# Turning the next stage's fields directly behind a group of sums, from stage 8 on

### What does this kernel compute?

```python
e = jnp.stack([tbl_f[ids[:, f]] for f in range(32)], axis=1)     # 512 x 32 x 64
p, q = e[:, ROW], e[:, COL]                                      # the 496 pairs
kp = jnp.einsum('bpj,ipj->bpi', p, kernel)
z = jnp.sum(kp * q, axis=-1)                                     # 512 x 496
h = jnp.concatenate([z, dense_ctx], axis=1)                      # 512 x 512
h = jnp.maximum(h @ W_top1 + b_top1, 0.0)
h = jnp.maximum(h @ W_top2 + b_top2, 0.0)
y = h @ W_top3
```

### What was edited?

`steps()` places the fields of the next stage otherwise from stage 8 on: at the latest place between eight and three steps ahead of the stage's end that lies directly behind a group of sums. Where no such place is found, it stays three steps ahead. The places of the sums are worked out in a function of their own, `sums_after`, which `build` now calls too.

```diff
+TURN_AT_SUMS = 8
+TURN_AHEAD = 8
...
         if l < STAGES - 1:
-            stage.insert(max(0, len(stage) - FIELDS_AHEAD), ("fields", l + 1))
+            at = max(0, len(stage) - FIELDS_AHEAD)
+            if l >= TURN_AT_SUMS:
+
+                sums_end = [i + 1 - len(order) for i in sums_after(order + stage)]
+                at = max([i for i in sums_end if len(stage) - TURN_AHEAD <= i <= at], default=at)
+            stage.insert(at, ("fields", l + 1))
         order += stage
     return order
+
+
+def sums_after(order):
+
+    steps_of_tiles = [i for i, step in enumerate(order) for _ in range(tiles_of(step))]
+    after = {}
+    for g in range(len(steps_of_tiles) // GROUP):
+        after.setdefault(steps_of_tiles[GROUP * (g + 1) - 1] + LAG, []).append(g)
+    return after
...
-    groups_after = {}
-    for g in range(GROUPS):
-        groups_after.setdefault(step_of_tile[GROUP * (g + 1) - 1] + LAG, []).append(g)
+    groups_after = sums_after(order)
```

### What does the profiler show before the change?

How to read it: one execution, slowest core, us unless ns; L and a number is a source line. 1 busy time by engine, 2 the same in 40 slices (tenths; PEclk the granted TensorE clock), 3 DMA queues, 4 the chain that set the end, 5 groups by cost and what they waited for, 6 DMA issues and landing times.

```text
span 229.0 us, 4108 instructions
## 1 busy us (share of the span) xinstructions
PE 210.2 (92%) x1272; PEld 90.0 (39%) x1272; DVE 165.5 (72%) x171; ACT 132.2 (58%) x935; POOL 103.8 (45%) x110
## 2 busy tenths in 40 slices
PE   0489888698999999999999999999999999999995
PEld 0135432223444443433333443444335433443473
DVE  1599545475988879878798788988898789850043
ACT  2011322202499995866863679999999977931110
POOL 1778777777777777777777774000000000000000
DMA  5999999411111111111111111000000000000000
GB/s 147 233 298 392 403 393 356 104 25 27 29 28 29 23 33 26 25 29 27 29 26 29 29 24 26 1 1 0 3 1 0 1 3 0 0 3 0 0 0 0
DMA packets 8956, 16.05 MB, mean 70 GB/s; under 512 B 3066, under 2 KB 3706, under 8 KB 8936
## 3 DMA queue, kind: packets, MB, share of 16 engines
q1 hardware_dynamic: 5334, 12.32, 16.5%
q0 software_dynamic: 3328, 3.41, 7.6%
q10 hardware_dynamic: 274, 0.07, 0.1%
HBM read 15.80 MB, written 0.00 MB: 69 GB/s over the span
## 4 chain that ended last, share of the span: by engine, by line
PE 63%; POOL 25%; issue 8%; DMA 3%; DVE 0%; DVEq 0%
PE slot L493 27%; PE z_ps L524 15%; POOL kept L318 14%; POOL gathered L318 11%; PE slot L502 9%; PE slot L540 6%; PE slot L574 3%; DMA ids_sb<-ids 2%; PE f_ps L480 2%; DMA gathered<-tbl,ids_sb 1%; PE slot L509 1%; PE f_ps L551 0%; DVE slot L438 0%; DVE early L440 0%; DVEq L170 0%
## 5 line engine op out<-in xcount | busy, mean ns | idle before, releaser
L417 DVE TENSOR_TENSOR prod<-slot,e_pair 128x1024 f32<-128x1024 f32 x92 | 108.5, 1216 | 30.7 <-PE slot L493 30.7
L337 ACT ACTIVATE prod<-prod 128x64 f32<-128x64 f32 x448 | 107.2, 241 | 23.5 <-DVE prod L412 23.2
L493 PE MATMUL slot<-e_pair,k_sb 64*128 64x512 f32 x368 | 93.2, 615 | 0.0
L337 ACT ACTIVATION_READ_ACCUMULATOR prod<-prod 128x1 f32 x448 | 83.7, 187 | 0.0
L318 POOL DMA_INDIRECT gathered<-tbl,ids_sb x72 | 71.1, 988 | 26.3 <-issue 21.6
L493 PEld LDWEIGHTS slot<-e_pair,k_sb 64*128 64x128 f32 x368 | 31.6, 185 | 44.9 <-DVE prod L417 20.0
L524 PE MATMUL z_ps<-prod,select 128*32 128x512 f32 x384 | 46.2, 598 | 0.0
L318 POOL DMA_INDIRECT kept<-tbl,ids_sb x32 | 32.0, 1001 | 9.8 <-issue 9.8
L412 DVE TENSOR_TENSOR prod<-slot,kept 128x1024 f32<-128x1024 f32 x28 | 34.0, 1215 | 3.3 <-PE slot L502 3.3
L348 ACT COPY e_pair<-f_ps 128x512 f32<-128x512 f32 x16 | 9.2, 576 | 44.6 <-PE f_ps L462 23.5
L502 PE MATMUL slot<-k_sb,e_pair 64*128 64x256 f32 x224 | 29.7, 383 | 0.0
(11 more groups left out here) (30 smaller groups left out, 58.1 us busy)
## 6 DMA issues: line engine op xcount, KB each, us to landing
early<-tbl SPq DMA_DIRECT2D x6, 240.0 KB
gathered<-tbl,ids_sb POOLq DMA_INDIRECT x72, 2.4
early<-w SPq DMA_DIRECT2D x1, 1024.0 KB, 9.0
k_sb<-k_pairs SPq DMA_DIRECT2D x1, 960.0 KB, 22.1
k_sb<-k_pairs SPq DMA_DIRECT2D x1, 896.0 KB, 21.7
k_sb<-k_pairs SPq DMA_DIRECT2D x1, 832.0 KB, 20.0
early<-small_ids SPq DMA_DIRECT2D x3, 256.0 KB
k_sb<-k_pairs SPq DMA_DIRECT2D x2, 384.0 KB, 10.5
```

Source lines behind the costliest of these rows:

```text
L337: last = nc.scalar.activation(rows[:, c, j, p, :], rows[:, c, j, p, :], ACT.Copy, accum_out=z_rows[:, 2 * q + j, at:at + 1])
L417: nc.vector.tensor_tensor(to.rearrange("p (f b) -> p f b", f=2), ps[:].rearrange("p (f b) -> p f b", f=2), other, ALU.mult).then_inc(mults ...
L493: last = nc.tensor.matmul(ps[:, f * B:(f + 1) * B], k_sb[rows, n, :], e_pair[rows, l, :], start=True, stop=True)
```

### How fast was the old version?

| what | before |
|---|---|
| time, median of 3 runs (lowest to highest) | 230.16 us (230.1 to 230.68) |
| the profiled execution: its own time, and its span | 230.94 us, 229.0 us |
| TensorE matmuls (PE) | 210.2 us busy, 92% of the span |
| VectorE (DVE) | 165.5 us, 72% |
| ScalarE (ACT) | 132.2 us, 58% |
| GpSimd (POOL) | 103.8 us, 45% |
| chain that ended last | PE 63%, POOL 25%, issue 8%, DMA 3% |

### Faster or slower?

Run time went up by 2.4%.

The changed kernel takes 236.22 us (median of 6 runs, 235.09 to 236.67) against 230.26 us for the kernel before in the same comparison. The ratio is 1.024, with a 95% interval of 1.0206 to 1.0274: slower. The profiled execution took 236.57 us, with a span of 234.5 us.

What follows compares the result with a forecast made beforehand. The prediction took the time as the moment stage 9's fields are turned, set by its last gather, plus TensorE's work behind it: 230.16 + 3.8 - 1.0, less some 0.3, gives 232.7 us, range 231.5 to 233.9.

Steps and rivals of the forecast that it cites:

- the gather sets the moment of the turn: End of stage 8: stage 9's last gather, landing at 82.28 us, not TensorE, decides when stage 9's fields are turned.
- the kernel gets slower: Whole kernel: slower by over 0.3%, given a chance of 0.87.
- 3.8 us for the work moved behind the gather: End of stage 8: three blocks and the wide form move behind stage 9's turn, adding 3.8 us to the path.
- 3.8 us more on the path: End of stage 8: TensorE stands from 78.50 to 82.28 us and its filling work moves behind the turn, costing 3.8 us.
- 1.0 us given back by saved switches: Stages 9, 10, 12 and 13: turns joining sums save a switch each, 0.8 to 1.2 us together; 1.0 subtracted.
- The 0.1 us a stage that the term adds for the way into the sums: Stages 9, 10, 12 and 13: perhaps 0.1 us saved on the way in, besides the switch of about 0.2 us.
- 0.3 us from VectorE's emptied backlog: During TensorE's stop: VectorE empties its backlog, taking some 0.3 us off the time.
- the way to "not slower": Behind 82 us: fewer waits for VectorE's products plus saved switches recover nearly 4 us, leaving about 230.2; within 0.3% had 0.07.

### Why was the prediction wrong?

**The main cause.** The turn of stage 9's fields (four transposes on TensorE) was moved ahead of the landing of its gather. TensorE, which works in order, stood 3.61 us; three blocks and a wide form, which used to fill this time, now lie behind the turn (3.6 us); and during the stop TensorE's clock fell from 2.4 to 1.2 GHz, so that the turn and the blocks behind it took longer (2.8 us in the profiled execution). With stage 9's gather made shorter, so that it landed in time, the same order took 230.42 us, and with that turn alone put back 230.68, against 230.47 for the kernel before beside them and 236.22 for the change.

| from the turn of stage 9's fields to the end of the span | us |
|---|---|
| kernel before | 146.68 |
| change, with that turn put back | 146.81 |
| change, gather made early (no wait) | 150.29 |
| change, TensorE kept busy through the wait | 150.29 |
| change | 153.06 |

**That the gather sets the moment of the turn, and that the kernel gets slower: right.** After the change the wait stood in the trace, 3.61 us long, with the gather as its releaser, and the turn started 0.04 us behind the landing.

**3.8 us for the work moved behind the gather: right.** Measured: 150.29 - 146.68 = 3.6 us.

**The step that failed: "3.8 us more on the path" as all that the stop costs.** The sum priced everything behind the stop at the durations of the kernel before, as if TensorE came out of a stop as it went in. It did not: the granted clock was 0.50, that is 1.2 GHz, from 81.0 to 87.5 us, and the three blocks took 5.25 us for 2.78. Keeping TensorE busy with extra matmuls through the same wait brought 236.2 us down to 234.0, and the profiled stretch behind the turn from 153.06 to 150.29 us. The medians differ by 2.2 us, less than the two profiled stretches do. The loss is not the same in each run of the changed kernel: the two with a mean clock of 0.993 took 235.1 and 235.2 us, the four with 0.977 or 0.985 took 235.9 to 236.7. The Trainium skill, in TensorE: Matmul & The Clock Gate, section "What's actually happening", says that the clock is gated by how busy TensorE has been recently and has two settings. These traces agree: stretches show 1.00 or 0.50, but for those in which the clock changes. The Trainium skill's same page, TensorE: Matmul & The Clock Gate, section "Why this matters for your kernels", advises against idle gaps between bursts of matmuls for this reason, and the 3.61 us of this case is such a gap. The trace of the kernel before did not show the step: behind its own stops of about 2 us the clock stayed at 1.00. A slower clock behind a stop of 3.61 us should still have been a term of the sum, or a reason for a wider range.

**1.0 us given back by saved switches: wrong.** The forecast took this off for turns that come to stand at a group of sums. With only the turn of stage 9's fields put back, and all others left at the sums, the kernel took 230.68 us against 230.47 (ratio 1.0007, 0.9997 to 1.0018): nothing was given back. The 0.1 us a stage that the term adds for the way into the sums stood on no row. The switch itself is real: a form behind sums or a turn takes 1.06 us for 0.86. The Trainium skill's TensorEngine Tiling (Array Packing), section "Key Properties", says that a change of the tiling mode drains TensorE, and this 0.20 us agrees with it. But four forms fewer behind sums or a turn, 0.8 us of switches, left the time of the same 89 forms as it was (84.99 us against 84.91), so the forms must have waited longer by about as much. Where a turn no longer parts them, forms run in a longer train, and the last block of one of six took 1.13 us; VectorE needs 1.15 us from one product to the next, and there are three PSUM slots for forms. That this wait takes the saving is read from the trace, and no run took it away.

**0.3 us from VectorE's emptied backlog: not seen.** The forecast took this off without a row for it. VectorE stood idle for 5.2 us in the kernel that kept TensorE busy, and the stretch behind the turn was the same 150.29 us as in the kernel without any wait. So the way to "not slower", that waits for VectorE's products behind the turn make the stop good, did not open either.

In all: 3.6 us for the moved work and 2.8 for the clock are the 6.4 us of the profiled stretch; the forecast had 3.8 - 1.3 = 2.5. The medians rose by 5.96 us, 3.5 more than forecast: about 2.2 are the clock, left out of the sum, and 1.3 the two amounts taken off it.

### What carries over to other kernels?

Before a step of an in-order engine is moved forward, compare the landing of its data with the new place, not the old: a step that fitted exactly behind its gather has nothing to give. If a move makes TensorE stand, price the stop twice, once for the work that no longer fills it and once for the work behind it, should the clock fall to half as it did here. And a switch saved on one engine is worth something only if the next engine has room: here, as the trace is read, forms at 0.86 us ran into products at 1.15.

### What did the runs show of the hardware?

- A stop can lower TensorE's clock in one execution and leave it in another, at the same length. In the kernel with only the late turn put back, a stop of 2.17 us that ended at about 35 us was followed by a clock of 0.50. In the profiled execution of the kernel before, a stop of 2.05 us at the same place left it at 1.00, and in that of the changed kernel so did one of 2.20 us. A fall there cost nothing that can be seen: of 19 runs of the kernel before, those with a mean clock of 0.991 to 0.993 took 230.1 to 231.4 us, and the three with 0.999 or 1.000 took 230.35 to 230.46. The timelines of PE and the windows, first the kernel with the late turn put back, then the kernel before, then the changed kernel:

```profile
34.98 0.99 PE L495 MATMUL f_ps<-ident,kept 128*128 128x128 f32 x4 [2.17 <-DMA kept<-tbl,ids_sb]
35.90 1.99 PE L524 MATMUL slot<-e_pair,k_diag 64*64 64x512 f32 x8
...
36.00:38.00 2.00, 2.00 (x10) 0.50 1.06 365
```

```profile
35.43 0.66 PE L480 MATMUL f_ps<-ident,kept 128*128 128x128 f32 x4 [2.05 <-DMA kept<-tbl,ids_sb]
36.01 1.09 PE L509 MATMUL slot<-e_pair,k_diag 64*64 64x512 f32 x8
...
36.00:38.00 2.00, 2.00 (x13) 1.00 1.04 369
```

```profile
34.70 0.66 PE L495 MATMUL f_ps<-ident,kept 128*128 128x128 f32 x4 [2.20 <-DMA kept<-tbl,ids_sb]
...
36.00:38.00 2.00, 2.00 (x16) 1.00 1.05 351
```

- Matmuls of 32 columns of weights that all write one strip of PSUM took 0.43 us a record (12.0 us for 28); spread over four strips, 28 of them took 3.60 us, 0.13 us a record.
